# Window scores by row halves, step-major scan buffers, and a keep-busy product left out in four slots of sixteen

## The chip, the cores and the metric

The kernel runs on one core of one Trainium2 chip. The metric is the device time of one execution in microseconds (us). The engines run side by side, each through its own list of instructions in order, and wait for each other through semaphores: TensorE (PE; PEld is its weight load), VectorE (DVE), ScalarE (ACT), GpSimd (POOL) and SyncE (SP), which issues transfers.

## The reference, cut to what matters

Four blocks on an input of 8 sequences, 1024 positions, 128 features, each added to its input after a layer norm:

```python
# 1. attention: 16 heads of 8, windows of 32 (a block of 32 queries sees 64 keys), and a latent part beside it
sc = einsum('bhnid,bhnjd->bhnij', Qb, Kw) / sqrt(8); sc = where(mask, sc, -inf)
local = einsum('bhnij,bhnjd->bhnid', softmax(sc), Vw)
lsc = einsum('bhsd,bhnd->bhsn', GQ, GK) / sqrt(8)      # latent heads, 64 pooled latents, causal
out = (sigmoid(Q.gl) * local + sigmoid(Q.gr) * (softmax(lsc) @ GV @ r_out_w)) @ w_out
# 2. a product with a weight quantized to fp8, and a bias
# 3. a recurrence over the 1024 positions
inp = x @ W_in.T + b_in; gate = sigmoid(inp @ W_gate.T + b_gate); u = inp @ B.T
def step(state, t): s = tanh(state @ A.T + u_t); s = gate_t * s + (1 - gate_t) * inp_t; return s
out = states @ W_out.T + b_out
# 4. eight experts, the top two for each token, with gated hidden layers of 512
```

## The kernel before

All four blocks run as one wave. A counter G goes from -240 up, and every engine's program is written out over G. At each G from 0 to 1023 there is one **step** of the recurrence for all 8 sequences: TensorE multiplies the last state (128 x 8) by A into the bank area U (L812), ScalarE takes the tanh in place (L1056), VectorE multiplies by the gate into R (L1450), and the next step's product waits for that. The rest of each engine's list is cut into small pieces and put between the steps. At each G the step comes first in every list, then the other work of that G, older units ahead of younger ones.

- **Units.** The attention of one sequence and 128 positions is a unit, 64 of them. Unit u begins at G = -212 + 16u and has pieces at k = 0 to 41. I call (G + 212) mod 16 the **slot** of a G; each slot comes once a unit, and holds the pieces k, k + 16 and k + 32 of three units.
- **Window scores.** At k = 1, 2 ScalarE copies the keys of four head groups of 32 rows into `kx`, each into columns of its own with zeros in the other rows; VectorE spreads the queries into `qx` at k = 2. One product of 128 x 128 by 128 x 256 (L733) gives the scores of one block of 32 queries for 16 heads; two of them fill bank `b5`. Blocks 0 and 1 are multiplied at k = 3, 4 and blocks 2 and 3 at k = 11, 14. For each pair VectorE adds the mask (L1345, k = 5 and 15) and takes the maximum (L1352, k = 6 and 16), GpSimd subtracts it (L1166, k = 8 and 19), ScalarE takes exp (L976, k = 10 and 21), TensorE turns the weights (L688, k = 15 and 24), and ScalarE copies them out (L1000 at k = 16, L1004 at k = 25). The latent scores (L658 to L660, k = 6) use `b5` too, after the first masked add.
- **Keep-busy product.** At each G below 846 TensorE runs `keep_busy()` (L601), a product of 512 f16 columns of zeros into bank `b7` that nothing reads.
- **Halves.** Every 64 steps, four sequences of 128 positions go through block 2 and the projections of block 3 (L773, L777, L781 on TensorE; L1198 to L1205 on GpSimd). Their results `inp`, gates and carry lie with the sequence outermost and time innermost. The drives (L791, L796), 16 in each 128 steps, feed 16 positions by 8 sequences of them to U with time outermost. The output projection (L822) takes the states of a sequence as its stationary operand.
- **Tail.** From G = 854 tiles of 256 tokens go through the experts.

## Time and profile before

| what | us |
|---|---|
| median of 3 runs (1807.88 to 1810.59) | 1810.17 |
| the profiled execution, its own time | 1814.46 |
| its span, first to last instruction | 1812.7 |

The median is the figure to be forecast. The profile is of one execution, 4.3 us above the median by its own time. In that execution the step at G = 0 comes at 229 us, the slots with a keep-busy product end near 1170 us, and the last step comes at 1418 us. The stretch from 229 to 1170 us holds 52 units of 16 steps. TensorE's clock is granted at either of two levels, 2.4 GHz (1.0 in the rows) or 1.2 GHz (0.5).

### The profile page before, as it was taken

How to read it: one execution, taken by the hardware profiler on the slowest of the kernel's cores; microseconds unless marked ns; L12 is line 12 of the kernel's file. 1: busy time of each engine (PE TensorE's matmuls, PEld its weight loads, DVE VectorE, ACT ScalarE, POOL GpSimd, SP SyncE). 2: the span in 40 equal slices, each digit the busy share in tenths (PEclk: the TensorE clock that was granted, in tenths of full speed). 3: DMA queues.
4: the chain of work that ended last, by engine and by line, in shares of the span. 5: the costliest groups of instructions: out<-in, count | busy, mean ns of one | idle time of the engine just before them, and what ended most of it. 6: DMA issues, size and time to landing. Idle time of an engine off the chain costs nothing.

```text
span 1812.7 us, 49393 instructions
## 1 busy us (share of the span) xinstructions
PE 1571.7 (87%) x18308; PEld 1206.0 (67%) x18308; DVE 1117.4 (62%) x3756; ACT 938.7 (52%) x3010; POOL 852.2 (47%) x1143
## 2 busy tenths in 40 slices
PE   1799899999999999899999999989888887999880
PEld 0466577677677676677667677657766676887770
DVE  5556666567766757757766676644554665776762
ACT  0456555445545555455554555524444565776660
POOL 3446433435634733644653473453232247725646
PEclk9999999999999999999999999958888999999995
DMA  5232999970000000000000000033244467886852
GB/s 127 94 95 78 327 349 348 349 246 9 18 2 4 24 2 2 24 4 2 15 12 2 5 22 2 2 108 111 95 123 130 124 188 233 258 255 203 278 168 68
DMA packets 172926, 204.08 MB, mean 113 GB/s; under 512 B 13216, under 2 KB 155632, under 8 KB 172688
## 3 DMA queue, kind: packets, MB, share of 16 engines
q1 hardware_dynamic: 148368, 115.92, 20.2%
q0 software_dynamic: 20432, 83.99, 14.6%
q8 instruction: 148, 2.42, 0.6%
q10 hardware_dynamic: 3888, 1.00, 0.3%
q14 instruction: 90, 0.74, 0.1%
HBM read 98.21 MB, written 102.66 MB: 111 GB/s over the span
## 4 chain that ended last, share of the span: by engine, by line
PE 60%; DVE 13%; POOL 10%; issue 7%; ACT 5%; DMA 2%; POOLq 0%; SPq 0%; DVEq 0%; ACTq 0%
PE psum L812 12%; PE psum L601 11%; PE psum L733 5%; POOL work L1240 5%; PE psum L688 3%; PE psum L742 2%; DVE work L1289 2%; PE psum L673 2%; DVE work L1450 2%; DVE work L1594 1%; PE psum L902 1%; PE psum L903 1%; PE psum L901 1%; ACT psum L1056 1%; DVE work L1587 1%
## 5 line engine op out<-in xcount | busy, mean ns | idle before, releaser
L1056 ACT ACTIVATE psum<-psum 128x8 f32<-128x8 f32 x1024 | 166.9, 163 | 567.4 <-PE psum L812 556.8
L812 PEld LDWEIGHTS psum<-work,w5T 128*128 128x128 f32 x2048 | 329.8, 199 | 175.6 <-DVE work L1450 144.8
L1450 DVE TENSOR_TENSOR work<-psum,work 128x8 f32<-128x8 f32 x1024 | 175.6, 172 | 436.4 <-ACT psum L1056 421.0
L812 PE MATMUL psum<-work,w5T 128*128 128x8 f32 x2048 | 374.1, 255 | 53.5 <-DVE work L1450 44.3
L601 PE MATMUL psum<-work,identh 128*128 128x512 f16 x1086 | 415.6, 388 | 5.4 <-issue 4.0
L870 PE MATMUL psum<-work 128*128 128x256 f16 x680 | 190.8, 281 | 13.4 <-issue 9.5
L1166 POOL TENSOR_TENSOR work<-work 128x512 f32<-128x512 f32 x128 | 136.7, 1068 | 125.6 <-DVE work L1352 125.4
L1587 DVE SCALAR_TENSOR_TENSOR work<-psum,work 128x256 f32<-128x256 f32 x340 | 152.0, 479 | 67.8 <-PE psum L872 62.7
L871 PE MATMUL psum<-work 128*128 128x256 f16 x680 | 191.4, 281 | 0.0
L872 PE MATMUL psum<-work 128*128 128x256 f16 x680 | 191.3, 281 | 0.0
L601 PEld LDWEIGHTS psum<-work,identh 128*128 128x128 f16 x1086 | 181.4, 167 | 12.0 <-issue 2.6
L733 PE MATMUL psum<-work 128*128 128x256 f32 x512 | 161.5, 398 | 2.7 <-ACT work L961 0.9
L1091 ACT CAST work<-work 128x512 f16<-128x512 f32 x170 | 104.8, 616 | 113.2 <-PE psum L903 58.0
L1229 POOL DMA_INDIRECT xs<-work x128 | 131.9, 1031 | 62.4 <-DVE work L1546 31.3
L1240 POOL DMA_INDIRECT work<-ys,work x128 | 128.5, 1004 | 67.3 <-issue 45.6
L1254 POOL DMA_INDIRECT work<-wd,work x85 | 85.6, 1007 | 156.2 <-PE psum L903 139.2
L1083 ACT ACTIVATE work<-psum,work 128x256 f32<-128x256 f32 x340 | 139.7, 473 | 6.5 <-PE psum L872 6.5
L901 PE MATMUL psum<-work 128*128 128x128 f16 x680 | 132.4, 229 | 0.0
L902 PE MATMUL psum<-work 128*128 128x128 f16 x680 | 132.4, 229 | 0.0
L903 PE MATMUL psum<-work 128*128 128x128 f16 x680 | 132.2, 229 | 0.0
L1594 DVE TENSOR_TENSOR work<-work 128x512 f16<-128x512 f32 x170 | 119.5, 704 | 5.4
L1175 POOL TENSOR_TENSOR work<-work 128x128 f32<-128x128 f32 x64 | 29.1, 454 | 186.3 <-DVE work L1385 186.1
(288 smaller groups left out, 3698.2 us busy)
## 6 DMA issues: line engine op xcount, KB each, us to landing
xs<-work SPq DMA_DIRECT2D x2, 13184.0 KB, 60.7
ys<-work SPq DMA_DIRECT2D x2, 13184.0 KB, 77.2
work<-xs SPq DMA_DIRECT2D x85, 128.0 KB
ys<-work SPq DMA_DIRECT2D x85, 128.0 KB
xs<-work SPq DMA_DIRECT2D x1, 9088.0 KB, 70.3
ys<-work SPq DMA_DIRECT2D x1, 9088.0 KB, 71.4
work<-in_W SPq DMA_DIRECT2D x24, 256.0 KB, 2.9
wd<-work SPq DMA_DIRECT2D x48, 128.0 KB, 1.9
```

The lines of the kernel that those rows point to most:

```text
L601: e.matmul(b7, m.identh[:, :], zeros.bitcast(F16)[:, 0:N5], start=True, stop=True)
L733: return e.matmul(b5[:, HG * KW * (b % 2):HG * KW * (b % 2 + 1)], qx[:, b, :, :].rearrange("p h q -> p (h q)"), kx[:, :, WIN * b:WIN * b + ...
L812: e.matmul(U[:, B * s:B * s + B], AT, R[:, :, past:past + 1].rearrange("p b o -> p (b o)"), start=False, stop=True, skip_group_check=True) ...
L870: e.matmul(o, W[:, 2 * n, f], x[:, 0:BIG], start=True, stop=False)
L871: e.matmul(o, W[:, 2 * n, f], x[:, BIG:2 * BIG], start=False, stop=False)
L872: last = e.matmul(o, W[:, 2 * n + 1, f], x[:, 0:BIG], start=False, stop=True)
L901: e.matmul(o, hh[:, ch, n], wf[i % 5][:, 4, f], start=False, stop=False)
L902: e.matmul(o, hh[:, ch, n], wf[i % 5][:, 5, f], start=False, stop=False)
L1056: e.activation(u, u, ACT.Tanh).then_inc(s_th, 1)
L1240: e.indirect_dma_start(yg[p % 2][:, b, v, :], None, m.ys[batch_of(p)][:, :], bass.IndirectOffsetOnAxis(slu[:, p, B * v + b:B * v + b + 1], ...
L1450: e.tensor_tensor(R[:, :, s:s + 1].rearrange("p b o -> p (b o)"), U[:, B * s:B * s + B], g[:, :, s:s + 1].rearrange("p b o -> p (b o)"), A ...
L1587: ins = e.scalar_tensor_tensor(hb[:, ch, :], bB[h][:, BIG * (ch % 2):BIG * (ch % 2) + BIG], wt[i % 5][:, 3 * DFF + NC4 + ch:3 * DFF + NC4 ...
```

## The change

Five things are changed together.

- `kx` has two group columns in place of four. Rows 0 to 63 and rows 64 to 127 are multiplied apart: for each block two products of 64 x 128 by 64 x 128 (L731 of the changed kernel), the upper half of the rows into `b5` and the lower into `b7`. Blocks 0, 1 stand at k = 3 and blocks 2, 3 at k = 4; nothing stands at k = 11 and 14.
- The softmax goes by head group and no longer by block: masked adds at k = 5, 6 (a bank each), maxima at 15, 16, the subtraction at 16, 18, exp at 19, 21, the turns at 23, 24 and the copies at 24, 25.
- `keep_busy()` is left out in slots 3 to 6. In slot 7 it waits for the unit's second masked add, since both use `b7`.
- The scan's buffers have time outermost and the sequence innermost: a step, and a drive, read neighbouring words, while a gate product reads runs of four words out of eight, and a stationary operand of the output projection has a stride of eight words.
- The remote product (L723) waits for the latent subtraction and no longer for the second masked add.

The core of the diff (the other lines only follow the new layouts):

```diff
-    kx = c.take(HG * XW).rearrange("p (g t) -> p g t", g=HG)
+    kx = c.take(2 * XW).rearrange("p (g t) -> p g t", g=2)
...
     def time_last():
-        return c.take(w).rearrange("p (b t) -> p b t", b=B)
+        return c.take(w).rearrange("p (t b) -> p t b", b=B)
     Sx, g, Cb, R = [time_last() for _ in range(4)]
-    inpV, gV, CV = [v.rearrange("p (b t) -> p b t", b=B) for v in (inpN, gN, CN)]
+    inpV, gV, CV = [v.rearrange("p (t b) -> p t b", b=B) for v in (inpN, gN, CN)]
...
                 elif k == 1:
-                    wait(e, s_ptd, u)
+                    wait(e, s_lat, u - 1)
...
                 elif k == 3:
                     e.wait_ge(s_kt, u + 1)
                     e.wait_ge(s_qx, u + 1)
                     wait(e, s_gr, u - 1)
+                    wait(e, s_lsub, u)
                     wait(e, s_sm, 2 * u)
                     scores(u, 0)
...
-                elif k == 11:
-                    e.wait_ge(s_lsub, u + 1)
-                    scores(u, 2)
-                elif k == 14:
-                    scores(u, 3).then_inc(s_sc, 1)
                 elif k in (12, 13):
                     if k == 12:
...
                         last.then_inc(s_v, 1)
-                elif k in (15, 24):
-                    n = 0 if k == 15 else 1
-                    e.wait_ge(s_exp, 2 * u + n + 1)
-                    if n:
+                elif k in (23, 24):
+                    r = k - 23
+                    e.wait_ge(s_exp, 2 * u + r + 1)
+                    if r:
                         e.wait_ge(s_gt, min(u + 2, NU))
                     else:
                         wait(e, s_lat, u)
-                        e.wait_ge(s_ql, u + 1)
-                    for i in range(2):
-                        for r in range(2):
-                            at = P * (2 * i + r)
-                            last = e.transpose((b3 if n else b4)[:, at:at + P],
-                                               Pr[:, 2 * n + i, 2 * r:2 * r + 2, :].rearrange("p g k -> p (g k)"), m.ident[:, :])
+                        e.wait_ge(s_ql, min(u + 2, NU))
+                    for b in range(NB):
+                        last = e.transpose((b3 if r else b4)[:, P * b:P * b + P],
+                                           Pr[:, b, 2 * r:2 * r + 2, :].rearrange("p g k -> p (g k)"), m.ident[:, :])
                     last.then_inc(s_t, 1)
                 elif k == 18:
...
                     e.wait_ge(s_ok, u + 1)
-                    e.wait_ge(s_sm, min(2 * u + 4, 2 * NU))
+                    e.wait_ge(s_lsub, min(u + 2, NU))
                     e.matmul(b5[:, 0:D], latT, m.routp[:, :], start=True, stop=True).then_inc(s_rm, 1)
...

-            def scores(u, b):
-                return e.matmul(b5[:, HG * KW * (b % 2):HG * KW * (b % 2 + 1)], qx[:, b, :, :].rearrange("p h q -> p (h q)"),
-                                kx[:, :, WIN * b:WIN * b + KW], start=True, stop=True)
+            def scores(u, n):
+
+                for b in (2 * n, 2 * n + 1):
+                    for r in range(2):
+                        rows = slice(KW * r, KW * r + KW)
+                        last = e.matmul((b5, b7)[r][:, P * b:P * b + P], qx[rows, b, :, :].rearrange("p h q -> p (h q)"),
+                                        kx[rows, :, WIN * b:WIN * b + KW], start=True, stop=True)
+                return last

             def weighted(u):
...
                             at = 18 * (HH * r + h)
-                            last = e.matmul(b4[WIN * b:WIN * b + WIN, at:at + 18], PT[:, b // 2, 2 * (b % 2) + r, WIN * h:WIN * h + WIN],
+                            last = e.matmul(b4[WIN * b:WIN * b + WIN, at:at + 18], PT[:, r, b, WIN * h:WIN * h + WIN],
                                             vx[:, 8 * b + 4 * r + h, :, :].rearrange("p g c -> p (g c)"), start=True, stop=True)
                 return last
...
                     e.wait_ge(s_in, q + 1)
-                    at = N5 * (q % 2)
-                    e.matmul(bZ, WgT, inpN[:, at:at + N5], start=True, stop=True).then_inc(s_pg, 1)
+                    mine = slice(HALF * (q % 2), HALF * (q % 2) + HALF)
+                    e.matmul(bZ, WgT, inpV[:, :, mine], start=True, stop=True).then_inc(s_pg, 1)

...
                 if at:
-                    last = e.matmul(o, AT, CV[:, :, at - 1:at + 15].rearrange("p b t -> p t b"), start=False, stop=True, skip_group_check=True)
+                    last = e.matmul(o, AT, CV[:, at - 1:at + 15, :].rearrange("p t b -> p (t b)"), start=False, stop=True, skip_group_check=True)
...
                 past = (s - 1) % P
-                e.matmul(U[:, B * s:B * s + B], AT, R[:, :, past:past + 1].rearrange("p b o -> p (b o)"),
+                e.matmul(U[:, B * s:B * s + B], AT, R[:, past:past + 1, :].rearrange("p o b -> p (o b)"),
                          start=False, stop=True, skip_group_check=True).then_inc(s_ch, 1)
...
                 for b in range(HALF):
-                    last = e.matmul(bZ[:, D * b:D * b + D], Sx[:, HALF * h + b, :], WoT, start=True, stop=True)
+                    last = e.matmul(bZ[:, D * b:D * b + D], Sx[:, :, HALF * h + b], WoT, start=True, stop=True)
                 last.then_inc(s_po, 1)
...
                     step(G)
-                if G < BUSY:
+                phase = (G - F0) % 16
+                if G < BUSY and not 3 <= phase <= 6:
+                    if phase == 7 and 0 <= G - F0 < 16 * NU:
+                        e.wait_ge(s_sm, 2 * ((G - F0) // 16) + 2)
                     keep_busy()
                 if 0 <= r - 1 < NJ:
...
                             e.wait_ge(s_ones, 3)
-                        wait(e, s_sc, 2 * u)
+                        wait(e, s_sc, u)
                     for g_ in (0, 1) if k == 1 else (2, 3):
                         rows = slice(WIN * g_, WIN * g_ + WIN)
-                        last = e.copy(kx[rows, g_, :], b3[rows, 0:XW])
+                        last = e.copy(kx[rows, g_ % 2, :], b3[rows, 0:XW])
                     if k == 2:
                         last.then_inc(s_kt, 1)
                 elif k == 3:
...
                     e.activation(glr[:, u % 2, :], b3[:, XW:XW + 2 * H], ACT.Tanh, scale=0.5).then_inc(s_gt, 1)
-                elif k in (10, 21):
-                    n = 0 if k == 10 else 1
+                elif k in (19, 21):
+                    n = 0 if k == 19 else 1
                     e.wait_ge(s_sub, 2 * u + n + 1)
                     wait(e, s_t, 2 * u - 1 + n)
-                    e.activation(Pr[:, 2 * n:2 * n + 2, :, :].rearrange("p b g k -> p (b g k)"),
-                                 Sc[:, n, :, :].rearrange("p u k -> p (u k)"), ACT.Exp).then_inc(s_exp, 1)
+                    e.activation(Pr[:, :, 2 * n:2 * n + 2, :],
+                                 Sc[:, n, :, :].rearrange("p (b g) k -> p b g k", b=NB), ACT.Exp).then_inc(s_exp, 1)
                 elif k == 12:
                     e.wait_ge(s_lsub, u + 1)
...
                         last.then_inc(s_vx, 1)
-                elif k == 16:
+                elif k == 24:
...
                 wait(e, s_r, P * j - (0 if h else 64))
                 half_ = slice(64 * h, 64 * h + 64)
-                e.copy(g[:, :, half_], gV[:, :, half_]).then_inc(s_g1 if h else s_g0, 1)
...
                 four = slice(HALF * q, HALF * q + HALF)
-                at = slice(N5 * (q % 2), N5 * (q % 2) + N5)
+                mine = slice(HALF * (q % 2), HALF * (q % 2) + HALF)
                 if k in (0, 32):
                     n = 0 if k == 0 else 1
...
                     wait(e, s_g1, q // 2)
-                    e.tensor_scalar(gN[:, at], gT, 0.5, 0.5, ALU.mult, ALU.add).then_inc(s_gl, 1)
+                    e.tensor_scalar(gV[:, :, mine], gT.rearrange("p (t b) -> p t b", b=HALF), 0.5, 0.5, ALU.mult, ALU.add).then_inc(s_gl, 1)
                 elif k == 48:
...
                     e.wait_ge(s_qkg, 3 * u + 2)
-                    wait(e, s_sc, 2 * u)
+                    wait(e, s_sc, u)
                     e.tensor_tensor(qx.rearrange("p b h q -> p h b q"),
                                     b4[:, 0:P].rearrange("p (o b q) -> p o b q", o=1, b=NB).broadcast_to([P, HH, NB, WIN]),
...
                     e.scalar_tensor_tensor(q, b4[LD:P, P:2 * P], ISQ, q, ALU.mult, ALU.subtract).then_inc(s_ql, 1)
-                elif k in (5, 15):
-                    n = 0 if k == 5 else 1
-                    e.wait_ge(s_sc, 2 * u + n + 1)
-                    wait(e, s_exp, 2 * u - 1 + n)
-                    e.tensor_tensor(Sc[:, n, :, :].rearrange("p (b g) k -> p b g k", b=2),
-                                    b5.rearrange("p (b g k) -> p b g k", b=2, g=HG),
-                                    m.cmask[:, 1 if j == 0 else 0, 2 * n:2 * n + 2, :].rearrange("p b (o k) -> p b o k", o=1).broadcast_to([P, 2, HG, KW]),
+                elif k in (5, 6):
+                    r = k - 5
+                    e.wait_ge(s_sc, u + 1)
+                    wait(e, s_exp, 2 * u - 1 + r)
+                    e.tensor_tensor(Sc[:, r, :, :].rearrange("p (b g) k -> p b g k", b=NB),
+                                    (b5, b7)[r].rearrange("p (b g k) -> p b g k", b=NB, g=2),
+                                    m.cmask[:, 1 if j == 0 else 0, :, :].rearrange("p b (o k) -> p b o k", o=1).broadcast_to([P, NB, 2, KW]),
                                     ALU.add).then_inc(s_sm, 1)
-                elif k in (6, 16):
-                    n = 0 if k == 6 else 1
-                    e.wait_ge(s_sm, 2 * u + n + 1)
-                    e.tensor_reduce(mx[:, n, :], Sc[:, n, :, :], axis=AX.X, op=ALU.max).then_inc(s_mx, 1)
+                elif k in (15, 16):
+                    r = k - 15
+                    e.wait_ge(s_sm, 2 * u + r + 1)
+                    e.tensor_reduce(mx[:, r, :], Sc[:, r, :, :], axis=AX.X, op=ALU.max).then_inc(s_mx, 1)
                 elif k == 7:
                     e.wait_ge(s_ls, u + 1)
...
                     e.wait_ge(s_z, 3)
-                e.tensor_tensor(R[:, :, s:s + 1].rearrange("p b o -> p (b o)"), U[:, B * s:B * s + B],
-                                g[:, :, s:s + 1].rearrange("p b o -> p (b o)"), ALU.mult).then_inc(s_r, 1)
+                e.tensor_tensor(R[:, s:s + 1, :].rearrange("p o b -> p (o b)"), U[:, B * s:B * s + B],
+                                g[:, s:s + 1, :].rearrange("p o b -> p (o b)"), ALU.mult).then_inc(s_r, 1)

             def states(j, n):
```

How TensorE's list moves, at three places of the unit near G = 359 to 370. `psum<-work` with 128x256 or 128x128 are score products; L601 is the keep-busy product and L812 or L811 the step. Slots 3 and 4 before:

```order
L812 MATMUL psum<-work,w5T 128x8 [waits w_step_state]
L601 MATMUL psum<-work,identh 128x512
L733 MATMUL psum<-work 128x256 [waits w_gated,w_masked,w_q_kept,w_k_kept]
L812 MATMUL psum<-work,w5T 128x8 [waits w_step_state]
L601 MATMUL psum<-work,identh 128x512
L733 MATMUL psum<-work 128x256
```

and in the changed kernel, where each slot has the four products of two blocks:

```order
L811 MATMUL psum<-work,w5T 128x8 [waits w_step_state]
L731 MATMUL psum<-work 128x128 [waits w_lshifted,w_gated,w_masked,w_q_kept,w_k_kept]
L731 MATMUL psum<-work 128x128 x3
L811 MATMUL psum<-work,w5T 128x8 [waits w_step_state]
L731 MATMUL psum<-work 128x128 x4
```

Both keep-busy products are gone, and all scores of the unit stand here. Slots 6 and 7 before (L652 are gates, L658 to L660 the latent scores, L781 a gate product that comes in one unit of four, L730 the attention's output product):

```order
L812 MATMUL psum<-work,w5T 128x8 [waits w_step_state]
L601 MATMUL psum<-work,identh 128x512
L652 MATMUL psum<-wg,xnT 32x32 x4
L658 MATMUL psum<-work 128x320 [waits w_masked,w_latents_spread,w_lq_low]
L659 MATMUL psum<-work 128x320
L660 MATMUL psum<-lmaskb,identb 128x64
L812 MATMUL psum<-work,w5T 128x8 [waits w_step_state]
L601 MATMUL psum<-work,identh 128x512
L781 MATMUL psum<-work,w5T 128x512 [waits w_inp]
L730 MATMUL psum<-wout,work 128x128 [waits w_mix_kept]
```

and now:

```order
L811 MATMUL psum<-work,w5T 128x8 [waits w_step_state]
L653 MATMUL psum<-wg,xnT 32x32 x4
L659 MATMUL psum<-work 128x320 [waits w_masked,w_latents_spread,w_lq_low]
L660 MATMUL psum<-work 128x320
L661 MATMUL psum<-lmaskb,identb 128x64
L811 MATMUL psum<-work,w5T 128x8 [waits w_step_state]
L601 MATMUL psum<-work,identh 128x512 [waits w_masked]
L780 MATMUL psum<-work,w5T 128x512 [waits w_inp]
L724 MATMUL psum<-wout,work 128x128 [waits w_mix_kept]
L682 MATMUL psum<-ident,work 128x128 [waits w_lq_low,w_lnormed,w_exp]
L682 MATMUL psum<-ident,work 128x128 x3
```

The keep-busy product of slot 6 is gone, that of slot 7 has a wait of its own (`w_masked`), and the first turns (L682) have moved behind it. Slots 14 and 15 before (L773 belongs to a half):

```order
L812 MATMUL psum<-work,w5T 128x8 [waits w_step_state]
L601 MATMUL psum<-work,identh 128x512
L733 MATMUL psum<-work 128x256
L812 MATMUL psum<-work,w5T 128x8 [waits w_step_state]
L601 MATMUL psum<-work,identh 128x512
L773 MATMUL psum<-ident,work 128x128 [waits w_scaled,w_normed3]
L773 MATMUL psum<-ident,work 128x128 x3
L688 MATMUL psum<-ident,work 128x128 [waits w_lq_low,w_lnormed,w_exp]
L688 MATMUL psum<-ident,work 128x128 x3
```

and now:

```order
L811 MATMUL psum<-work,w5T 128x8 [waits w_step_state]
L601 MATMUL psum<-work,identh 128x512
L811 MATMUL psum<-work,w5T 128x8 [waits w_step_state]
L601 MATMUL psum<-work,identh 128x512
L772 MATMUL psum<-ident,work 128x128 [waits w_scaled,w_normed3]
L772 MATMUL psum<-ident,work 128x128 x3
```

The last score product and the first turns have left these slots.

## Rows read from the trace of the kernel before

**Rows 1.** Busy time by stretch (us from the start), then granted clock, DMA share, GB/s.

```profile
40.00:229.00 189.00, 163.53 (x2116) 106.19 (x2115) 111.74 (x284) 100.29 (x267) 99.31 (x127) 0.99 0.46 149
229.00:1170.00 941.00, 886.16 (x10896) 668.51 (x10895) 618.88 (x2324) 503.37 (x1830) 448.07 (x668) 0.98 0.21 68
1170.00:1260.00 90.00, 80.43 (x538) 57.47 (x539) 38.78 (x153) 34.87 (x128) 42.71 (x53) 0.69 0.30 99
...
743.40:746.80 3.40, 3.40 (x20) 2.78 (x16) 2.05 (x7) 0.91 (x5) 2.20 (x3) 0.50 0.06 19
592.10:595.50 3.40, 3.40 (x38) 2.63 (x38) 2.75 (x10) 1.93 (x8) 3.04 (x4) 1.00 0.12 39
```

**Rows 2.** The chain that ended last, 229 to 1170 us: shares of the stretch.

```profile
by line: PE psum L812 18.0%; PE psum L601 16.1%; PE psum L733 7.6%; PE psum L688 4.2%; PE psum L742 3.7%; issue 3.5%; PE psum L673 2.7%; DVE work L1289 2.6%; PE psum L696 2.2%; PE psum L791 2.1%; PE psum L796 1.7%; PE psum L723 1.6%; DVE wo
```

**Rows 3.** Groups, 229 to 1170 us: busy us, mean ns | idle before us, releaser.

```profile
L1345 DVE TENSOR_TENSOR work<-psum,cmask 128x512 f32<-128x512 f32 x102 | 70.0, 686 | 0.0
...
L976 ACT ACTIVATE work<-work 128x512 f32<-128x512 f32 x102 | 63.9, 626 | 0.0
...
L791 PE MATMUL psum<-work,w5T 128*128 128x128 f32 x104 | 31.0, 387 | 0.0
...
L1201 POOL TENSOR_TENSOR work<-work 128x512 f32<-128x512 f32 x12 | 15.3, 1273 | 1.0
```

**Rows 4.** TensorE in order of time (start us, us): pieces of three stretches.

```profile
603.51 0.38 PE L640 MATMUL psum<-xnT,wq 128*128 128x128 f32 x2
603.73 0.39 PE L641 MATMUL psum<-xnT,wgq 128*128 128x128 f32 x2
...
615.21 0.39 PE L812 MATMUL psum<-work,w5T 128*128 128x8 f32 x2
615.46 0.38 PE L601 MATMUL psum<-work,identh 128*128 128x512 f16 x1
615.67 0.59 PE L733 MATMUL psum<-work 128*128 128x256 f32 x2
616.10 0.34 PE L812 MATMUL psum<-work,w5T 128*128 128x8 f32 x2
616.30 0.38 PE L601 MATMUL psum<-work,identh 128*128 128x512 f16 x1
616.61 0.43 PE L673 MATMUL psum<-wv,xnT 128*32 128x64 f32 x16
616.97 0.39 PE L812 MATMUL psum<-work,w5T 128*128 128x8 f32 x2
...
358.06 0.60 PE L791 MATMUL psum<-work,w5T 128*128 128x128 f32 x2
358.49 0.21 PE L708 MATMUL psum<-work 128*128 128x72 f16 x1
```

**Rows 5.** The chain, pieces from 617 to 622 us: start us, us, what.

```profile
618.58 1.18 DVE work L1424
...
620.21 0.49 PE psum L733 x2
620.69 0.12 PE psum L812 x2
...
621.05 0.44 PE psum L688 x4
```

**Rows 6.** ScalarE in order of time: step tanhs at half and at full clock.

```profile
743.04 0.16 ACT L1056 ACTIVATE psum<-psum 128x8 f32<-128x8 f32 x1 [1.89 <-PE psum L812]
...
747.14 0.16 ACT L1056 ACTIVATE psum<-psum 128x8 f32<-128x8 f32 x1 [1.23 <-PE psum L812]
...
592.10 0.16 ACT L1056 ACTIVATE psum<-psum 128x8 f32<-128x8 f32 x1 [0.35 <-PE psum L812]
...
593.99 0.16 ACT L1056 ACTIVATE psum<-psum 128x8 f32<-128x8 f32 x1 [0.58 <-PE psum L812]
594.83 0.16 ACT L1056 ACTIVATE psum<-psum 128x8 f32<-128x8 f32 x1 [0.68 <-PE psum L812]
```

**Rows 7.** ScalarE at one slot 3: tanh, another cast, latent query.

```profile
606.26 0.27 ACT L967 ACTIVATE work<-psum 128x128 f16<-128x128 f32 x1
```

**Rows 8.** The chain that ended last, 40 to 229 us: shares of the stretch.

```profile
by line: PE psum L601 22.1%; PE psum L733 10.7%; POOL rstd L1126 5.6%; DVE work L1289 4.8%; issue 4.8%; PE psum L688 4.6%; PE psum L673 3.5%; PE psum L742 2.9%; DVE work L1345 2.9%; PE psum L723 2.4%; POOL rstd L1149 2.2%; PE psum L637 2.0%
```

27 lines of the change are left out of this document (14 added, 13 removed).

## The prediction

> **What bounds the kernel now.** I read the stretches first, then the chain, then the groups on it, then single instructions in order of time. From 229 to 1170 us TensorE is busy for 886 of 941 us at a granted clock of 0.98 [rows 1], and the stretch holds 52 units: 18.1 us each, 1.13 us a step. The shortest step between two tanhs is 0.84 us (593.99 to 594.83) [rows 6]; the rest is work in between. The chain says whose: the step's product has 18.0%, the keep-busy product 16.1%, the score products 7.6%, the turns (L688) 4.2%, the two kinds of drives 2.1% and 1.7% [rows 2]. So TensorE's list sets the end in most slots. A slot costs it 0.20 to 0.25 us for the step, 0.21 for the keep-busy product, then its own work: 615.21 to 616.10 is such a slot with one score product of 0.43, 0.89 in all [rows 4]. That is only 0.05 above the shortest step, so whatever leaves such a slot gains 0.05, not its length. It gains all of it where something heavier stands in the same slot or VectorE had it late: at 618.58 VectorE's 1.18 us is followed on the chain by a score product of 0.49 [rows 5].
>
> **The change, part by part** (us over the run, 52 units unless said).
>
> Scores leave slots 11 and 14. Half of 7.6% of 941 is 36 us on the chain [rows 2]. In slot 11 the floor lets 0.05 of 0.43 through [rows 4, 6]; in slot 14 the whole 0.49 in the unit shown, little in lighter ones [rows 5]. I take a third: **-12** (0 to -36).
>
> The first turns leave slot 15. The slot is 620.69 to 621.49 with 0.44 of turns [rows 5]; it lies above the floor where a half's turns or a drive stand beside them. Half of 4.2% of 941 is 20 us; I take **-14**.
>
> Slot 7 gets them, and its keep-busy product waits for the second masked add. That add (0.69 [rows 3]) starts when the multiplication of slot 6 is done. Slot 7's step starts some 0.3 us after this multiplication and takes 0.2, so TensorE stands for 0.25 us more, then come 0.21, 0.22 for L730's like and 0.44 for the turns; slot 8's step, which everybody waits for, is late behind them. The multiplication in between is itself 0.84 us or more after the last, which hides about half. I come to 0.33 a unit: **+17** (+8 to +30). Where L781 also stands in slot 7, one unit in four, all 0.44 shows, and this is in it.
>
> Keep-busy products leave slots 3 to 6. A quarter of 16.1% of 941 is 38 us, but slots 3 and 4 spend it on the scores (next but one), in slot 6 the latent product waits for the first masked add at 0.69 after the step's multiplication with or without it, and in slot 5 an exp of 0.63 on ScalarE lies beside [rows 3]. I take 0.08 a unit: **-4** (0 to -15).
>
> Exp of the first head groups moves to ScalarE's slot 3. There it meets the latent query of 0.27 [rows 7]: 0.63 + 0.27 + 0.16 for the tanh is 1.06 with nothing else, and one unit in four also copies a half's `x3` there, as many elements as an exp. Queued behind it are the query, which the latent scores need, and slot 4's tanh, which every step needs. Slots of 0.85 to 1.05 become 1.1, and 1.7 once in four: **+12** (+5 to +20).
>
> Scores in slots 3 and 4, now by row halves. No row shows a row split; two rows bound it. A pass of 128 f32 columns takes 0.11 (603.51 to 603.73 is two) [rows 4]. Eight products of two 64-column passes with the columns of the array split take 0.36 (616.61 to 616.97), 0.045 each, which is less than one pass: the second pass of one lies beside the first of the next [rows 4]. If row halves do this, four products of two passes take five passes' time, 0.53; if not, eight, 0.85. Going into such a split costs too: keep-busy to L673 takes 0.31 where keep-busy to L733 takes 0.21 [rows 4], so 0.10, and I take the same for going back. A slot is then 0.20 + 0.10 + 0.53 + 0.10 = 0.93 to 0.98 against 0.89: 0.09 twice a unit, **+9** (0 to +41 with the start). The column split is the nearest row, so 0.53 is my value.
>
> By the Trainium skill (TensorEngine Tiling, Key Properties) tiles load weights and multiply independently, and a change of the tiling mode drains the engine. Two halves wholly side by side would take four passes' time, 0.43 in place of 0.53, and my forecast would be 13 us lower; the draining speaks against this change, and the 0.10 of [rows 4] agrees with it.
>
> Drives read neighbouring words. A drive's two passes take 0.43 (358.06 to 358.49) against 0.22 for the same size from neighbouring words (603.51 to 603.73) [rows 4]. On the chain they have 3.8% of 941, 36 us [rows 2]; half is **-18** (0 to -22).
>
> The output projection's stationary operand gets a stride. No row shows a strided weight load. From below it costs nothing; from above it doubles as the drives' read did: eight passes of 0.11 become 0.85 longer, twice in 128 steps, 14 times before the last step. I take the upper end, since the strided read is the nearest row: **+12**. The gate product reads runs of four words: 0 to +14, I take 0. The step's own product reads eight words side by side: by the drives' 0.21 us for 256 columns, 13 ns a step, 0 to **-13**; I take 0, since most of a step's 0.25 is not reading. GpSimd, VectorE and ScalarE get runs of four in three instructions of a half; I take 0 (rival 3).
>
> The start, 40 to 229 us, has no steps: 12 units, scores 10.7% and keep-busy 22.1% of the chain [rows 8]. There the same waits for masked adds stand against a product or two fewer: **-6** (-15 to 0).
>
> Sum so far: -12 - 14 + 17 - 4 + 12 + 9 - 18 + 12 - 6 = **-4**.
>
> The clock. Three steps of the same slots take 4.10 us at a granted clock of 0.50 and 2.73 at 1.00 [rows 1, 6]: 1.37 in 3.4 us, so each us at the half level costs 0.40. It has fallen for about 38 us in the stretch now (0.02 of 941, twice). From 1170 to 1260 us, where nearly no keep-busy product is left, the clock is 0.69 although TensorE is busy for 80 of 90 us [rows 1]. That is what the product buys. A quarter of it goes, and with it the cheap passes of two score products, in slots 3 to 6 and in 11 and 14. A quarter of the loss of 0.29 is 0.07, 136 us at the half level, **+55**: the upper end; the lower is 0. The slots in question still have scores in them, unlike those after 1170, so I take two fifths: **+22**, clock 0.95.
>
> Sum: +18. Against the profiled execution's own 1814.5 that is 1832; the median stands 4.3 lower, so the forecast is **1828**, with a range of its own of 1812 to 1848.
>
> **Rivals.**
>
> 1. The clock holds, and the kernel is faster. For it: TensorE waits nowhere long in the changed list. Against it: the 0.69 of [rows 1]. Then -4 is left, and with a free weight load and a cheaper step down to -29: 1781 to 1806, I say 1794. It decides once the stretch spends less than some 10 us more at the half level than now, which is a clock of 0.97 or above. The Trainium skill (TensorE: Matmul & The Clock Gate, Why this matters for your kernels) asks only that TensorE not stand idle between bursts of products, which this change keeps to; by that rule the clock holds and this rival comes true. The 0.69 of [rows 1] disagrees with it.
> 2. The row halves do not lie side by side: 0.32 more in each of two slots of 64 units, +41, and a busier TensorE, so 10 less for the clock: 1859.
> 3. GpSimd's gate steps with runs of four words take up to twice their 1.27 us [rows 3]; three of them bring the carry 3.8 us late to the drives, 14 times, +53 at most, and about +30 behind its slack: 1858. Nothing speaks for it but that no such row exists.
>
> **How the numbers follow.** Forecast 0.42, rival 1 0.34, rival 2 0.18, rival 3 0.06. About 0.2% (3.6 us) is what a measurement of this kernel can tell from no change. Faster: 0.33 of rival 1 and 0.03 of the forecast's low end, 0.36. Same: 0.01 and 0.06, 0.07. Slower: the other 0.57. The range is 1783 to 1866: it leaves out the lowest tenth, in rival 1, and as much at the top of rivals 2 and 3.
>
> **What would show it.** In the changed profile: the granted clock from 229 us to the last unit, 0.95 (0.97 or above is rival 1). Eight score passes of one slot within 0.55 us of each other's starts (0.85 is rival 2). A drive's two passes in 0.22. A gap before slot 7's keep-busy product that the masked add ends. Tanhs of slots 3 and 4 at 1.1 us, slots 15 and 0 at 0.85 to 0.9. Output-projection passes at twice the spacing. I am wrong if the exps come late from GpSimd, whose subtractions now stand behind each 128 steps' moments, or if the shares I took of the chain's pieces are off: they are readings of a few units.

## The result

The changed kernel takes 1927.54 us (median of 3 runs, 1907.08 to 1934.07) against 1810.17: a ratio of 1.062, 95% interval 1.051 to 1.072. It is slower, as forecast, but by 117 us and not by 18, and 61 us above the top of the range. Its three runs spread over 1.4%, those of the kernel before over 0.15%.

The profiled execution is the fastest of the three, 1907.08 us. The page of the changed kernel, TensorE's busy time and the granted clock in 40 slices:

```profile
span 1904.3 us, 49876 instructions
...
PE 1602.1 (84%) x18549; PEld 1267.8 (67%) x18549; DVE 1109.7 (58%) x3756; ACT 940.8 (49%) x3010; POOL 846.9 (44%) x1143
...
PEclk9999999978889788888879799865998998999995
```

Slices 5 to 27 hold the steps with keep-busy products. The clock row shows 9 up to slice 8 and then mostly 7 and 8, beside a TensorE that is busy for 8 or 9 tenths. The stretches that answer to [rows 1] (busy us of PE, PEld, DVE, ACT, POOL, then granted clock, DMA share, GB/s):

```profile
40.00:221.00 181.00, 142.66 (x2165) 97.46 (x2167) 105.80 (x284) 100.77 (x267) 98.45 (x127) 0.99 0.45 145
221.00:1282.00 1061.00, 958.90 (x11235) 753.04 (x11235) 623.30 (x2358) 510.41 (x1852) 450.17 (x674) 0.86 0.19 63
1282.00:1372.00 90.00, 79.37 (x540) 60.94 (x540) 42.25 (x150) 38.24 (x135) 37.54 (x49) 0.74 0.35 113
1372.00:1504.00 132.00, 113.49 (x1070) 89.33 (x1070) 69.43 (x259) 66.04 (x236) 40.48 (x45) 0.94 0.41 127
```

To compare the same work I cut by steps of the recurrence. Step 0 came at 229.3 us and comes at 220.9; step 832 came at 1186.4 and comes at 1282.2; step 1023 came at 1417.7 and comes at 1504.4.

| part | before | changed | difference |
|---|---|---|---|
| start, to step 0 | 229.3 | 220.9 | -8.4 |
| steps 0 to 832 | 957.1 | 1061.3 | +104.2 |
| steps 832 to 1023 | 231.3 | 222.2 | -9.1 |
| after the last step | 395.0 | 399.9 | +4.9 |

So one stretch of 52 units holds the loss. The clock row of a trace can be read as intervals at the half level. Up to step 832 they sum to 54 us before and 308 us now, in 13 and 46 pieces. The first 128 steps have no part in it: they take 142.0 us before and 140.4 now, with 14 us at the half level in each. Why the clock holds there, with the same slots thin, no run here shows. To part the clock from the rest I fitted the time from each tanh to the next by its place in the pattern of 64 steps and by its time at the half level. The second, the price of a us at the half level times their sum, is the cost of the clock; what is left is the time that the lists take at full clock:

| steps 0 to 832 | before | changed |
|---|---|---|
| us at the half level, up to step 832 | 54 | 308 |
| cost of it in the fit | 25 | 132 |
| all else | 932 | 930 |

Each further us at the half level cost 0.42 us (107 by 254), which agrees with the 0.40 of the prediction. All else moved by 2 us. **In the profiled execution the whole loss is the clock**; the experiments below test it. That execution is 93 us slower than the one before, the medians differ by 117. The other execution of the median's time had a clock of 0.871 over its span against 0.885, which is some 54 us more at the half level; at 0.42 that would be 23 us (an estimate), and the two times are 20 apart.

### The profile page after: what moved, and what is told of

It reads as the page before. It is cut to its first block, busy times and chain, and to the rows that moved or that the text cites. A ratio compares the mean times of both kernels' runs of the same rounds, so it can differ in the third digit from the quotient of the medians.

```text
span 1904.3 us, 49876 instructions
## 1 busy us (share of the span) xinstructions
PE 1602.1 (84%) x18549; PEld 1267.8 (67%) x18549; DVE 1109.7 (58%) x3756; ACT 940.8 (49%) x3010; POOL 846.9 (44%) x1143
## 4 chain that ended last, share of the span: by engine, by line
PE 55%; DVE 14%; POOL 9%; issue 9%; ACT 8%; DMA 2%; SPq 0%; POOLq 0%; ACTq 0%; DVEq 0%
PE psum L811 13%; PE psum L601 8%; POOL work L1242 4%; PE psum L682 4%; PE psum L731 2%; DVE work L1452 2%; ACT psum L1058 2%; PE psum L741 2%; DVE work L1291 2%; PE psum L821 2%; PE psum L669 2%; DVE work L1596 1%; DVE work L1589 1%; DVE work L1347 1%; DMA work<-ys,work 1%
## 5 line engine op out<-in xcount | busy, mean ns | idle before, releaser
L811 PEld LDWEIGHTS psum<-work,w5T 128*128 128x128 f32 x2048 | 357.8, 218 | 210.9 <-DVE work L1452 172.9
L811 PE MATMUL psum<-work,w5T 128*128 128x8 f32 x2048 | 406.2, 271 | 89.3 <-DVE work L1452 81.4
L1452 DVE TENSOR_TENSOR work<-psum,work 128x8 f32<-128x8 f32 x1024 | 169.2, 165 | 534.2 <-ACT psum L1058 520.7
L601 PE MATMUL psum<-work,identh 128*128 128x512 f16 x815 | 330.2, 416 | 8.3 <-DVE work L1347 5.4
L601 PEld LDWEIGHTS psum<-work,identh 128*128 128x128 f16 x815 | 142.5, 177 | 18.6 <-DVE work L1347 9.8
L902 PE MATMUL psum<-work 128*128 128x128 f16 x680 | 128.3, 225 | 0.0
L901 PE MATMUL psum<-work 128*128 128x128 f16 x680 | 128.2, 225 | 0.0
L900 PE MATMUL psum<-work 128*128 128x128 f16 x680 | 128.2, 225 | 0.0
L731 PE MATMUL psum<-work 64*128 64x128 f32 x1024 | 95.8, 312 | 13.6 <-ACT work L963 9.7
L1173 POOL TENSOR_TENSOR work<-work 128x64 f16<-128x64 f32 (+7 forms) x64 | 49.6, 776 | 117.3 <-ACT work L987 116.9
```

What stands on the lines that cost most here:

```text
L601: e.matmul(b7, m.identh[:, :], zeros.bitcast(F16)[:, 0:N5], start=True, stop=True)
L731: last = e.matmul((b5, b7)[r][:, P * b:P * b + P], qx[rows, b, :, :].rearrange("p h q -> p (h q)"), kx[rows, :, WIN * b:WIN * b + KW], sta ...
L811: e.matmul(U[:, B * s:B * s + B], AT, R[:, past:past + 1, :].rearrange("p o b -> p (o b)"), start=False, stop=True, skip_group_check=True) ...
L1452: e.tensor_tensor(R[:, s:s + 1, :].rearrange("p o b -> p (o b)"), U[:, B * s:B * s + B], g[:, s:s + 1, :].rearrange("p o b -> p (o b)"), A ...
```

## The profile after, step by step

The chain that ended last, from 221 to 1282 us, which answers to [rows 2]:

```profile
by line: PE psum L811 18.9%; PE psum L601 11.6%; PE psum L682 5.7%; issue 5.5%; PE psum L731 3.5%; PE psum L741 3.3%; DVE work L1291 2.9%; ACT psum L1058 2.8%; DVE work L1452 2.7%; PE psum L821 2.4%; PE psum L690 2.3%; PE psum L669 2.1%; PE
```

The keep-busy product fell from 16.1% to 11.6%, the scores from 7.6% to 3.5%, the turns rose from 4.2% to 5.7%. The output projection (L821) is new among the first.

TensorE in order of time, at full clock (start us, us): a drive, the scores of slots 3 and 4, and the output projection in one slot.

```profile
520.29 0.38 PE L795 MATMUL psum<-work,w5T 128*128 128x128 f32 x2
520.51 0.39 PE L640 MATMUL psum<-xnT,wq 128*128 128x128 f32 x2
...
521.75 0.34 PE L811 MATMUL psum<-work,w5T 128*128 128x8 f32 x2
522.35 0.72 PE L731 MATMUL psum<-work 64*128 64x128 f32 x8 [0.25 <-ACT work L963]
522.99 0.39 PE L811 MATMUL psum<-work,w5T 128*128 128x8 f32 x2
523.31 0.72 PE L731 MATMUL psum<-work 64*128 64x128 f32 x8
523.95 0.39 PE L811 MATMUL psum<-work,w5T 128*128 128x8 f32 x2
...
531.62 2.17 PE L821 MATMUL psum<-w5T,work 128*128 128x128 f32 x8
533.63 0.20 PE L702 MATMUL psum<-work 128*128 128x72 f16 x1
```

The drive takes 0.22 us (520.29 to 520.51) as worked out. The four products of two blocks, eight passes, take 0.64 us with the change back from the split (523.31 to 523.95; predicted 0.53 + 0.10), and slot 4 is 0.96 us from step to step (predicted 0.93 to 0.98). The row halves do lie side by side. The eight passes of the output projection take 2.01 us (531.62 to 533.63).

The scores of a slot 4 at the half level:

```profile
650.37 0.59 PE L811 MATMUL psum<-work,w5T 128*128 128x8 f32 x2
650.89 1.23 PE L731 MATMUL psum<-work 64*128 64x128 f32 x8
652.05 0.59 PE L811 MATMUL psum<-work,w5T 128*128 128x8 f32 x2
```

Here the slot is 1.68 us, 0.72 more than at full clock.

ScalarE in slot 3 of the unit near G = 175, at full clock:

```profile
427.67 0.16 ACT L1058 ACTIVATE psum<-psum 128x8 f32<-128x8 f32 x1 [0.35 <-PE psum L811]
427.86 0.59 ACT L1039 COPY work<-psum 128x512 f32<-128x512 f32 x1
428.34 0.63 ACT L978 ACTIVATE work<-work 128x512 f32<-128x512 f32 x1
428.87 0.27 ACT L969 ACTIVATE work<-psum 128x128 f16<-128x128 f32 x1
429.03 0.18 ACT L1058 ACTIVATE psum<-psum 128x8 f32<-128x8 f32 x1
```

The exp (L978) now stands between another copy and the latent query, nothing in the row waits, and tanh to tanh is 1.36 us. The same slot of the kernel before was 0.84 (428.40 to 429.24 us there), with the same copy and the query in it.

TensorE in slot 7 of another unit:

```profile
291.07 0.37 PE L811 MATMUL psum<-work,w5T 128*128 128x8 f32 x2
291.64 0.39 PE L601 MATMUL psum<-work,identh 128*128 128x512 f16 x1 [0.20 <-DVE work L1347]
291.87 0.38 PE L724 MATMUL psum<-wout,work 128*128 128x128 f32 x2
292.09 0.60 PE L682 MATMUL psum<-ident,work 128*128 128x128 f32 x4
292.52 0.29 PE L811 MATMUL psum<-work,w5T 128*128 128x8 f32 x2
```

There is the gap that the second masked add (L1347) ends, 0.20 us idle, and behind it L724 and the turns; 1.45 us from step to step.

Groups, 221 to 1282 us (busy us, mean ns | idle before), which answer to [rows 3]:

```profile
L1347 DVE TENSOR_TENSOR work<-psum,cmask 128x512 f32<-128x512 f32 x102 | 70.0, 686 | 0.0
L978 ACT ACTIVATE work<-work 128x512 f32<-128x512 f32 x103 | 64.6, 627 | 2.9 <-POOL work L1168 2.2 <-issue 0.4
L821 PEld LDWEIGHTS psum<-w5T,work 128*128 128x128 f32 x96 | 23.8, 333 | 1.3 <-DVE X L1495 1.1
L1203 POOL TENSOR_TENSOR work<-work 128x512 f32<-128x512 f32 x13 | 16.5, 1272 | 1.1
L1043 ACT ACTIVATE work<-psum,bcol 128x512 f32<-128x512 f32 x13 | 15.4, 1181 | 0.0
```

Masked adds and exps cost what they did. GpSimd's gate step is 1272 ns against 1273, so runs of four words cost it nothing. A weight load of the output projection takes 333 ns; it was 191. ScalarE's write of `inp` (L1043), which now puts neighbouring positions eight words apart, takes 1181 ns; it was 683.

The mean time from tanh to tanh at full clock, by slot (each the mean over the four kinds of units), shows the moves:

```
slot      0    1    2    3    4    5    6    7    8    9   10   11   12   13   14   15    sum
before  0.95 1.01 1.23 0.96 1.11 1.21 1.17 1.04 0.89 1.33 1.42 0.85 1.06 1.02 1.47 1.27  17.97
changed 0.86 0.95 1.19 1.33 0.95 1.19 1.03 1.48 0.96 1.48 1.37 0.84 0.99 1.02 1.21 1.08  17.93
```

## The experiments

My theory of the clock: TensorE's list has become too thin for the clock in two places of a unit, slots 3 to 6 (keep-busy products out) and slots 11 to 15 (score products and turns out), and what is lost is time at the half level. A rival, the order: the new places of the work are at fault in themselves (row halves, the exp in slot 3, the wait in slot 7). A second rival, the layout: that of the scan's buffers is at fault.

In every table "clock" and "else" are the two parts of steps 0 to 832 by the fit described above. They and the half-level times belong to the one profiled execution of each kernel; the time that stands first is the median. The price of a us at the half level comes out at 0.34 to 0.50 in these kernels, so a part is good to a few us at best. The kernel before, run beside each batch, had medians of 1810.6 to 1811.5.

**The omission alone.** The kernel before, keep-busy products left out in slots 3 to 6 and nothing else:

```diff
-                if G < BUSY:
+                if G < BUSY and not 3 <= (G - F0) % 16 <= 6:
```

> The kernel before, with the keep-busy product left out in slots 3 to 6 and nothing else changed; no output changes. Theory C (the clock): what cost the changed kernel its time is the granted clock, which falls where TensorE's list gets thin. Here a quarter of the keep-busy products goes but all score products stay where they are, so the fall should be smaller than the changed kernel's 250 us more at the half level: 60 to 150 us more at the half level from 229 us on to the last unit, at 0.35 to 0.41 us each, +20 to +60 us, 1830 to 1870. Theory W (waits and order): the time went to the wait in slot 7, exp in slot 3, the strided weights; none of these is here, and a product less in four slots gives 0 to -15 us, 1795 to 1810, clock as before at 0.98.

1823.69 us, ratio 1.006 (1.004 to 1.008). Its stretch:

```profile
231.00:1204.00 973.00, 902.30 (x10832) 689.51 (x10831) 624.21 (x2358) 508.34 (x1851) 452.78 (x674) 0.94 0.20 65
```

128 us at the half level, clock +23, else -7. The omission frees a little time and costs three times as much in clock. It is a fifth of the changed kernel's clock loss, not all of it. The half level was inside what I expected, the median 6 us below it; that nothing but waits and order counts (a clock of 0.98, no loss) is out.

**Slots 3 to 6 filled.** The changed kernel with its keep-busy product back in slot 3 and, in slots 4 to 6, a product of 320 columns of zeros into a part of bank `b3` that nobody uses then:

```diff
+            def fill():
+                e.matmul(b3[:, 192:512], m.identh[:, :], zeros.bitcast(F16)[:, 0:320], start=True, stop=True)
...
-                if G < BUSY and not 3 <= phase <= 6:
+                if G < BUSY and 4 <= phase <= 6:
+                    fill()
+                elif G < BUSY:
```

> The changed kernel with something in slots 3 to 6 again: the 512-column keep-busy product in slot 3, and in slots 4 to 6 one of 320 columns of zeros into columns of b3 that nobody reads. The wait in slot 7 and the new order stay. Theory C: the time at the half level falls from 305 us to 120 or less in the stretch with units, and the time to 1850 or less (1907 to 1934 now). Theory W: four products more in the same waits, no gain; 1925 or a little more.

1884.08 us, 1.041 (1.040 to 1.043). That is a gain, but less than expected: 156 us at the half level are left where I had 120 at most, and the time is not below 1850.

**Slots 11, 14, 15 filled.** The changed kernel with the keep-busy product twice there:

```diff
+                    if phase in (11, 14, 15):
+                        keep_busy()
```

> The changed kernel with the keep-busy product twice in slots 11, 14 and 15, which the scores and turns have left; slots 3 to 6 stay thin. Theory C: slots 11 to 15 were the other thin place, so part of the fall goes: 100 to 200 us at the half level in the stretch with units, 1855 to 1890. Theory W: three products more a unit, mostly under VectorE's work: 1925 to 1935.

1890.44 us, 1.043 (1.040 to 1.046), with 193 us at the half level: both at the upper end of what was expected.

**Both filled.**

```diff
+                if G < BUSY and 4 <= phase <= 6:
+                    fill()
...
+                    if phase in (11, 14, 15):
+                        keep_busy()
```

> The changed kernel with both fillings: something in slots 3 to 6 again (as before: a product of 320 columns of zeros into b3 in slots 4 to 6, the 512-column one in slot 3), and the keep-busy product twice in slots 11, 14 and 15. The clock theory says: the half level back to about 50 to 80 us before the last unit (308 in the changed kernel, 156 and 193 with one filling each), which at 0.35 is 25 to 40 less than with one filling; the products cost a little: 1850 to 1870. What is left above 1810 is then the order itself (slots 3 and 7).

1866.14 us, 1.032 (1.029 to 1.035), as expected; the half level keeps 89 us, a little more than the 50 to 80 expected. The three stretches, slots 3 to 6 filled, then 11, 14, 15, then both:

```profile
231.00:1251.00 1020.00, 926.84 (x11443) 706.09 (x11443) 626.15 (x2358) 509.82 (x1852) 449.86 (x674) 0.93 0.19 63
```

```profile
233.00:1263.00 1030.00, 942.31 (x11391) 720.50 (x11391) 627.02 (x2358) 509.83 (x1852) 450.61 (x674) 0.91 0.19 62
```

```profile
234.00:1234.00 1000.00, 929.24 (x11600) 690.10 (x11599) 624.77 (x2359) 510.44 (x1853) 450.95 (x674) 0.96 0.19 64
```

Each adds products whose results nothing reads to the engine that already bounds the kernel, and each is faster than the changed kernel. The clock goes from 0.86 to 0.93, 0.91 and 0.96. Where the falls begin says the same. I put each fall of the granted clock to the slot in which it begins:

| kernel | falls in slots 2 to 7 | in slots 13 to 1 | in 8 to 12 | half level, us | clock, us | else, us |
|---|---|---|---|---|---|---|
| before | 3 | 4 | 5 | 54 | 25 | 932 |
| changed | 24 | 20 | 1 | 308 | 132 | 930 |
| omission alone | 11 | 6 | 4 | 128 | 48 | 925 |
| 3 to 6 filled | 8 | 14 | 1 | 156 | 59 | 962 |
| 11, 14, 15 filled | 27 | 0 | 2 | 193 | 79 | 951 |
| both filled | 8 | 4 | 3 | 89 | 37 | 963 |

Filling slots 3 to 6 takes the falls from 24 to 8 there and leaves 14 at the unit's end; filling 11, 14 and 15 removes all 20 at the unit's end and leaves those in slots 2 to 7. The omission alone adds 8 in slots 2 to 7 and 2 at the unit's end, so the falls at the unit's end come with the scores and turns that left; no run parts these two. The slot in which a fall begins need not hold its cause, so the weight lies on the fillings and not on this table. They settle that the clock is the cause and that both places have a part in it. The table also says what the fillings cost: 32, 21 and 33 us of "else".

**No keep-busy product at all.** The kernel before, without the product from the first unit on, to see what the whole of it is worth:

```diff
-                if G < BUSY:
+                if G < F0:
```

> The kernel before without the keep-busy product from the first unit on. It measures what the product buys as a whole and whether a quarter of it was worth a quarter. Leaving out a quarter (slots 3 to 6) gave 74 us more at the half level and +13 us. If it were proportional, all of it gives 300 us more and the time stays below 1880. If the clock tips where the list is thin on average, it is at the half level nearly throughout, 700 us or more, and the time is above 1950, even though 832 instructions are gone from the busiest engine.

1926.26 us, 1.063 (1.058 to 1.069):

```profile
228.00:1315.00 1087.00, 1026.09 (x10205) 853.69 (x10204) 622.67 (x2358) 510.53 (x1852) 452.31 (x674) 0.68 0.18 60
```

739 us at the half level, clock 235, else 852. In time that lies between the two cases I expected (below 1880, above 1950), at the half level it is the second. The stretch of the kernel before had a clock of 0.98 with TensorE busy for 94% of it [rows 1]; here it is 0.68, also at 94%. The changed kernel keeps 12 of 16 of these products and is as slow as the kernel with none: their price stays in the lists, and half of what they buy is gone (107 of 210 us of clock).

**The layout alone.** The kernel before with the step-major buffers and nothing else:

```diff
     def time_last():
-        return c.take(w).rearrange("p (b t) -> p b t", b=B)
+        return c.take(w).rearrange("p (t b) -> p t b", b=B)
...
-    inpV, gV, CV = [v.rearrange("p (b t) -> p b t", b=B) for v in (inpN, gN, CN)]
+    inpV, gV, CV = [v.rearrange("p (t b) -> p t b", b=B) for v in (inpN, gN, CN)]
```

(and the lines that follow from it: drives, step, gate, output projection)

> The kernel before with the step-major scan buffers alone. From the changed kernel's trace: drives 0.22 in place of 0.43 for two passes (-18), the output projection's eight passes at 2.0 in place of 0.85 (+16), the cast of inp on ScalarE 1.18 in place of 0.68 (+5): about +3, 1805 to 1820, and the clock about as before. If the layout carried a large part of the loss by itself (a strided access that the terms miss), it would be above 1840.

1805.27 us, 0.997 (0.995 to 0.999), as expected. In a profiled execution of 1814.19 us: 75 us at the half level, clock 35, else 926.

**Scores without the layout.** The changed kernel with the old buffers, the same lines the other way:

```diff
     def time_last():
-        return c.take(w).rearrange("p (t b) -> p t b", b=B)
+        return c.take(w).rearrange("p (b t) -> p b t", b=B)
```

> The changed kernel with the scan buffers in their old layout: row halves, softmax by head group, keep-busy left out in slots 3 to 6. If parts add, this is the changed kernel less the layout's -5: 1925 to 1945, 250 us or more at the half level. If the layout and the thin list work on each other (neighbouring reads make TensorE's list thinner still), it is 1880 to 1915 and spends clearly less time at the half level.

1908.49 us, 1.055 (1.050 to 1.059). 292 us at the half level, clock 111, else 942. The interval overlaps that of the changed kernel. So most of the loss is in the scores, turns and omission, and the layout by itself gains 5 us: it is not the layout. But the parts do not add as I expected (1925 to 1945): this median is 19 us below the changed kernel's, while the profiled executions are alike (1910.87 and 1907.08). Whether the layout costs some of these 19 us once the list is thin stays open.

**Slot 7.** Both fillings, and no keep-busy product in slot 7 (its wait goes to slot 8's):

```diff
-                    if phase == 7 and 0 <= G - F0 < 16 * NU:
+                    if phase == 8 and 0 <= G - F0 < 16 * NU:
...
+                elif G < BUSY and phase != 7:
```

> The version with both fillings, with the keep-busy product of slot 7 left out too, so that the first product to wait for the second masked add is slot 8's, where the add is long done. If the wait is what makes slot 7 take 1.49 to 1.65 us at full clock, against 1.04 before, the slot falls to 1.2 and the kernel by 0.3 a unit, 15 to 20 us, unless the clock takes it back (a product less). If it is the four turns alone, slot 7 falls by the product's 0.21 at most.

1862.02 us, 1.030 (1.026 to 1.034). Slot 7 goes from 1.49 to 1.23 us at full clock. It is 1.99 with the gate product in it, with or without the keep-busy product; in the other units it is 0.35 shorter, more than the product's own 0.21, so the wait had a part. The half-level time rises from 89 to 121 us: else is 955 against 963, but clock 49 against 37. The medians differ by 4 us and their intervals overlap, so nothing is shown to be won: most of what the order gains the clock takes back.

**The layout mended.** The kernel before with the new layout, except that the states keep the sequence outermost, so that the output projection's stationary operand has no stride, and ScalarE writes `inp` in neighbouring words and reads the bank with a stride:

```diff
-    Sx, g, Cb, R = [time_last() for _ in range(4)]
+    Sx = c.take(w).rearrange("p (b t) -> p b t", b=B)
+    g, Cb, R = [time_last() for _ in range(3)]
...
-                    e.activation(inpV[:, :, mine].rearrange("p t b -> p b t"), bZ.rearrange("p (b t) -> p b t", b=HALF), ACT.Identity, bias=m.bcol[:, 0:1]).then_inc(s_in, 1)
+                    e.activation(inpV[:, :, mine], bZ.rearrange("p (b t) -> p t b", b=HALF), ACT.Identity, bias=m.bcol[:, 0:1]).then_inc(s_in, 1)
```

> The kernel before with the step-major scan buffers, but the states kept with the sequence outermost (the output projection's stationary operand reads neighbouring words, VectorE writes with a stride) and inp read from the bank with the sequence innermost. Against the step-major layout alone (1805.3): 14 times 1.16 us of the output projection back, -12 to -16, the cast 1.18 back to 0.68 if runs of four are what it wants, -5: 1783 to 1795. If strided weights were not what cost the projection its 2.0 us, nothing moves.

1794.39 us, 0.993 (0.990 to 0.995), 0.7% faster than the kernel before and as expected. The profiled execution took 1779.59, 15 us less than the median, so its parts flatter the kernel: 36 us at the half level, clock 12, else 921. The groups from 229 to 1170 us that answer to the weight load and the write above, and the sum of states, which now writes with a stride:

```profile
L1460 DVE TENSOR_TENSOR work<-work 128x256 f32<-128x256 f32 x25 | 15.7, 629 | 0.3 <-DVE work L1451 0.3
...
L823 PEld LDWEIGHTS psum<-w5T,work 128*128 128x128 f32 x96 | 11.6, 191 | 2.9 <-DVE X L1494 1.7 <-DVE work L1460 1.2
L1042 ACT ACTIVATE work<-psum,bcol 128x512 f32<-128x512 f32 x13 | 8.9, 682 | 0.0
```

Weight load and write are back at 191 and 682 ns; the sum of states pays, 629 ns against 447, on an engine that has the time.

**Everything mended in the changed kernel.** Both fillings and the mended layout:

```diff
+                if G < BUSY and 4 <= phase <= 6:
+                    fill()
...
+                    if phase in (11, 14, 15):
+                        keep_busy()
...
-                    last = e.matmul(bZ[:, D * b:D * b + D], Sx[:, :, HALF * h + b], WoT, start=True, stop=True)
+                    last = e.matmul(bZ[:, D * b:D * b + D], Sx[:, HALF * h + b, :], WoT, start=True, stop=True)
```

> The changed kernel with both fillings and with the states and inp as in the better layout (b_lay_sx). The layout gave 11 us there; here 1866 less 11 to 16: 1850 to 1857. What is left above the kernel before is the order: slot 3 (exp) and slot 7 (turns behind the gate product), 0.4 and 0.5 us a unit at full clock.

1846.86 us, 1.019 (1.015 to 1.024). 99 us at the half level, clock 42, else 951. Even so, and 3 us better than I expected, the order of the scores does not pay.

**The mended layout with one more product.** The kernel of the mended layout with the keep-busy product twice in slot 14:

```diff
+                    if (G - F0) % 16 == 14:
+                        keep_busy()
```

> The better layout on the kernel before (1794) with the keep-busy product twice in slot 14, where VectorE has the step late. If the clock's last 36 us at the half level before the last unit fall in such places, half of them go and the product is hidden: 1785 to 1794. If not, one product more in a slot that TensorE bounds in some units: 1795 to 1802.

1793.88 us, 0.991 (0.988 to 0.994). 26 us at the half level, clock 12, else 923: the same as without it, within the interval. That the product would take away half of the 36 us is not shown. Both are faster than the two kernels of this study.

## Why the prediction was right and wrong

The direction was right; the size was not, and one step carries that.

- **The clock, +22 with an upper end of 55: the step that failed.** Measured +107 on steps 0 to 832. Two of its parts held. The price of the half level was right (0.42 against 0.40 us each). The omission in slots 3 to 6 alone costs 23 us of clock, all that I had allotted to the whole change. What failed is the rest of the step: "with it the cheap passes of two score products, in slots 3 to 6 and in 11 and 14" was named and then got no price of its own. The upper end was a share of the keep-busy product's worth alone, so it could not reach what happened. The score products and turns that left slots 11, 14 and 15 opened a second thin place, with 20 falls where there had been 4, and the scores now in slots 3 and 4 are sixteen passes of 64 rows and 128 columns, run in pairs, for eight passes of 128 rows and 256 columns in four slots. I also reduced the term because the slots "still have scores in them", while in the changed kernel 20 of 45 falls begin in slots 3 to 6. Filling either place gives back 73 and 53 us of clock, both together 95, so the two are not independent; which share belongs to which can't be told more closely.
- **How the clock term was read.** The stretch from 229 to 1170 us holds 817 steps, 51 units of 18.4 us and not 52 of 18.1. And the keep-busy products run on to 1201 us, not to 1170, while the attention's last pieces end in the same place; so the 0.69 of 1170 to 1260 us did not show what the product alone buys. The kernel with none has 0.68 while the attention runs in full, so the figure that I used was right by luck. A quarter of it, 136 us at the half level, is half of the 254 that came; the omission alone brought 74.
- **Rival 1, the clock holds (0.34):** false, 0.86 in the stretch. By the rule of the Trainium skill that stood beside it (TensorE: Matmul & The Clock Gate, Why this matters for your kernels) the clock should have held, since TensorE is busy for 958.9 of 1061 us and is nowhere idle for more than 2.6, against 2.9 at most in the kernel before; this trace disagrees with it.
- **Rival 2, row halves one after the other (0.18):** false, 0.64 us for eight passes with the change back, the sum of 0.53 and 0.10 that was forecast. **Rival 3, GpSimd (0.06):** false, 1272 ns.
- **Scores out of 11 and 14, turns out of 15: -26.** In the table by slot, slots 14 and 15 give 0.26 and 0.19 us, slot 0 behind them 0.09, slot 11 the 0.01 that the floor lets through. That is 0.55 a unit, 29 us, the drives' share of it included. Right.
- **Slot 7: +17.** Measured 0.44 a unit, 23 us. The wait is as described, 0.20 us idle in the unit shown; but it leaves TensorE idle only 14 times in the stretch, 2.9 us in all, and mostly in the earlier units, while the turns' 0.44 shows in full. With the gate product the slot went from 1.43 to 1.99 us.
- **Slots 3 and 4: +12 and +9.** With the -4 of the omission I had +17 for slots 3 to 6. Slot 3 is 0.37 longer (19 us): the exp costs more than I took, since most units have another copy in that slot, not one in four. Slot 4 is 0.16 shorter (8 us), where I had it 0.09 longer: its score slot is 0.96, as worked out, but its mean before was 1.11 and not the 0.89 of the one I read. Slots 5 and 6 are 0.16 shorter together. The sum is +3.
- **Drives -18, output projection +12.** The drive's 0.22 us was right. The projection's eight passes take 2.01 us, where I had 1.7, so +16. The write of `inp`, 0.5 us longer, 13 times in the stretch, was not foreseen: I had put ScalarE's part at nothing. The layout alone lowers "else" by 6 us, and my two terms come to -6 as well: the unforeseen write and the projection are made up for by gains I had put at nothing, the step's among them, if not by the fit.
- **Tanhs at full clock**, as listed to show the steps: slots 3 and 4 at 1.33 and 0.95 (said: 1.1), slots 15 and 0 at 1.08 and 0.86 (said: 0.85 to 0.9). **Start -6:** -8.4. **Sum without the clock** for the stretch, +2: measured -2. Eight terms together were right to 4 us, which is luck in part: slots 3 to 6 were 14 us too high, slot 7 was 6 too low, and slot 9, which had no term, is 0.15 a unit longer, 8 us. The clock's term, a share of a share, was out by 85.
- **After step 832** no term was given. Steps 832 to 1023 are 9.1 us shorter and have 63 us at the half level against 86; at 0.40 each that would be all of it (an estimate).

Left open: why the first 128 steps keep the clock, why fillings leave 89 us at the half level where the kernel before has 54, and whether the scores moved alone, with slots 3 to 6 as they were, would cost 34 us of clock (the kernel with slots 3 to 6 filled is the nearest, and not quite it).

## What to carry to other kernels

When a change takes products away from a TensorE that is kept fast by products nobody needs, price every product that leaves and every pass that gets shorter, useful ones too, place by place in the repeating pattern; a share of the busy time says nothing of it. Test it by putting empty products back into the places that became thin: if the kernel gets faster with more work on its busiest engine, and the granted clock rises with it, the clock was the cause. A layout that helps one reader (drives, 0.43 to 0.22 us) is best given to that reader alone, and the stride put where an idle engine pays for it.

## What the runs showed of the hardware

- **Granted clock.** It stood at 0.86 over 1061 us with TensorE busy for 90% of them, at 0.68 in the kernel without keep-busy products with TensorE busy for 94%, and at 0.98 in the kernel before, also at 94% [rows 1]. Busy share does not foretell it.
- **Row split.** Eight f32 passes of 64 rows by 128 columns take 0.64 us up to the next full product (523.31 to 523.95), where eight passes of the full array at 0.11 would take 0.88 (an estimate from the drive's two in 0.22).
- **Strided weight load.** A load of 128 f32 columns with a stride of eight words takes 333 ns against 191, and eight passes that need one each 2.01 us.
- **ScalarE.** Writing 512 words a row with neighbours eight words apart takes 1181 ns against 683; reading the bank with a stride and writing runs of four costs nothing (682).
- **VectorE.** A sum of 256 words a row takes 629 ns with the two operands in step-major order and the result not, against 447 with all three in the old order.
